# An eighth expert's weights in the shared part, and twelve row numbers ahead of the last stores

## The chip, the cores and the metric

One core of one Trainium2 chip runs the kernel. The metric is the time of one execution on the device in microseconds, the median of several runs. TensorE (PE) does the matrix products and transposes, VectorE (DVE) and ScalarE (ACT) work on tiles, GpSimd (POOL) issues the DMAs that gather and scatter rows, and SyncE (SP) issues nearly all others. Each engine works through its own instructions in order; semaphores tie them together.

## What is computed

Two layers of a gated transformer block on 4 x 512 tokens of 512 numbers. The part that this case is about is the mixture of experts of the first layer, cut down here:

```python
h = relu(einsum('td,ndf->ntf', flat, shared_w1) + shared_b1[:, None, :])   # 2 shared experts
out = flat + einsum('ntf,nfd->td', h, shared_w2) + shared_b2.sum(0)
scores = sigmoid(flat @ centroids.T) + bias
vals, idx = top_k(scores, 4)                        # 4 of 16 experts for each token
gating = zeros_like(scores).at[arange(T)[:, None], idx].set(vals)
gating = gating / clip(gating.sum(-1, keepdims=True), 1e-08)
for w1, b1, w2, b2, g in routed:                    # 16 routed experts, 352 hidden units
    rout += (relu(flat @ w1 + b1) @ w2 + b2) * g[:, None]
x = x + tanh(g_ffn[0]) * (out + rout)
```

Ahead of it stands an expert choice by token number, behind it a cross attention and a lookup of splines.

## The kernel before

`phase_ffn` (lines 860 to 1466) holds the expert choice of the front (class `Front`), the shared experts with the routing, and the routed experts, as one block in which each engine has one program.

**The shared part.** 16 tiles of 128 tokens go through a pipeline of beats, written out by the helper `beats`: a stage with a lag of k does tile b - k in beat b. On SP a beat can hold a load of a tile (`load`), the store of its result (`store`, line 967, lag 7), the turned rows (`turn`) and weights of a routed expert (`early`). Products are made in f16 with a high and a low half of each operand, so the f32 weights of a routed expert (w1 and w2, 704 and 768 KB) are loaded raw (`weights(n)`, lines 982 and 983), ScalarE writes the high halves (`split(n)`, line 1124), VectorE the low halves (`low(n)`, line 1257). `early_beat` says in which beat expert n is split; SP loads it two beats ahead. Before the change that holds for experts 0 to 6 (`EARLY = 7`).

**Where the weights lie.** 16 slots of one expert each. Expert n ends in slot 15 - n; its raw weights lie in slot 13 - n (`raw_at`), so a split overwrites what expert n - 2 had there, and waits for the low halves of n - 2 (semaphore `rolo`, two counts for each expert). The tiles of the front and of the shared part lie in the same memory; `first_slots`, slot 7, is the border between those below it (`near`, and the shared part's own) and those above (`far`), so that in the shared part only the slots from 7 on are free.

**The seam.** When the last tile is routed, VectorE makes a table of the 79 routed tiles, `tab2` (expert and first row of each). SP loads for each tile its 128 row numbers and gates from the list in memory (`entry_load`, line 991: it reads the tile's first row from the table and issues a DMA of 1 KB); POOL needs them to gather the tile's rows (line 1070). `lists_done` loads numbers 0 to 3 in beat 20, ahead of the last three stores. Behind the stores SP waits until the last ones have landed and then loads weights and numbers in turn:

```python
            for n in range(EARLY, direct - 1):
                weights(n)
                first_entries(min(2 * (n - EARLY) + 4, FIRST), min(2 * (n - EARLY) + 6, FIRST))
```

**The routed part.** The helper `pipeline` runs 79 tiles through beats of the same kind. On TensorE a beat b holds the transposes of tile b (`turn`, line 279; they wait for the gather), the second product of tile b - 3 (`rdown`, line 1433) and the first product of tile b - 1 (`rup`, line 1444), which waits for the weights of all experts up to the tile's number (`ready`). ScalarE does in beat b the hidden layer of tile b - 2 (line 1167), the result of tile b - 3 (line 1156) and, where `late_beat` says so, the split of an expert; VectorE copies the transposes of tile b (line 1311), makes the low halves of the hidden layer of tile b - 2 (line 1316) and the low halves of that expert. POOL gathers tile n and adds the result of tile n - 5 to the output (line 1077). From tile 12 on SP loads the row numbers beat by beat (`entries`); in beat 12 the weights of expert 14 stand behind number 12 and ahead of number 13 (`last_weights`), and they wait for the low halves of expert 13. Expert 15 comes in small pieces.

Of the kernel before, what the change touches and what calls it, by code (L numbers as in the profile page):

```python
# [20 lines left out]
NT = TOK // P  # L21
# [4 lines left out]
NS, NR, KR = 2, 16, 4  # L26
# [272 lines left out]
def turn_of(n):  # L299

    return It(n // 2, n % 2)


KEY_FIRST, KEY_LATE = 4, 12
# [553 lines left out]
def phase_ffn(nc, S, sb, ps, a, R, K, shared, routed, wt_at):  # L858
# [7 lines left out]
    W1, W2 = KD * FF, FB * D  # L866
    EW = 2 * (W1 + W2)
    NP = PIECES
    EARLY, FIRST = 7, 12
    direct = NR - 1  # L870
    QW, QBEAT = KD * D, 42
    with ExitStack() as mem:
# [17 lines left out]
        pY = [ps(mem, f"shpY{i}", [P, D]) for i in range(2)]  # L890
        pR = ps(mem, "shpR", [P, D])
        pCw = ps(mem, "shpC", [P, D])
        first_slots = wt_at + (NR - EARLY - 2) * 2 * EW
        near, far = Place(nc, nc.sbuf_base, first_slots), Place(nc, first_slots, nc.sbuf_top)
        front = Front(nc, S, a, R, K, shared, {"b1r": b1r, "bias": bias, "rb1": rb1, "part": part, "vt": vt, "sq": ksq, "ss": kss, "rr": krr}, far, near, pH, pY, pR)
        keys = front.keys
# [37 lines left out]
        def final(n):  # L934

            return (NR - 1 - n) * EW

        def raw_at(n):

            return max(NR - 3 - n, 0) * (EW // 2)  # L940

        q_at, q_raw = final(0), final(1) // 2
        early_beat = {5 + 2 * k: k for k in range(EARLY)}
        late_beat = {n: beat for n, beat in zip(range(EARLY, direct), (3, 4, 5, 7, 8, 9, 10, 12))}
        small_beats = (12, 13, 14, 15)

        def beats(stages, first, last):

            for b in range(first, last):
                for stage, lag, start, stop in stages:  # L950
                    if start <= b - lag < stop:
                        stage(It((b - lag) // 2, (b - lag) % 2))

        LAST = NT + 8
# [3 lines left out]
        def _(e):  # L958
# [16 lines left out]
            def weights(n):  # L975
                at = raw_at(n)
                if n == 0:
                    S.wait(e, "kyv", turn_of(NT - 1))
                if n == EARLY - 2:
                    for p in range(2):  # L980
                        S.wait_moved(e, "kykout", turn_of(NT - 1 - p))
                e.dma_start(raw[:, at:at + W1], a["rw1"][n]).then_inc(S.sem(f"roraw{n}"), 16)
                e.dma_start(raw[:, at + W1:at + W1 + W2], a["rw2"][n]).then_inc(S.sem(f"roraw{n}"), 16)

            def early(it):
                if it.n in early_beat:
                    weights(early_beat[it.n])
# [5 lines left out]
            def first_entries(start, stop):  # L993
                for n in range(start, stop):
                    entry_load(Single(n)).then_inc(S.sem(f"rofirst{n}"), 16)
# [6 lines left out]
            def lists_done(it):  # L1002
# [3 lines left out]
                e.wait_ge(S.sem("shtable"), 2)  # L1006
                first_entries(0, 4)

            def values_out(it):
                keys.store_values(e, KEY_LATE + it.n)  # L1010

            def keys_out(it):
                keys.store(e, KEY_LATE + it.n)
            beats([(lists_done, NT + 4, 0, 1), (load, 0, 0, NT), (store, 7, 0, NT), (turn, 2, 0, NT), (early, -2, 0, LAST), (values_out, 2, 0, NT - KEY_LATE), (keys_out, 7, 0, NT - KEY_LATE)], -2, LAST - 1)
            e.wait_ge(S.sem("shdown"), NT)
            for p in range(2):
                S.wait_moved(e, "shstore", It(NT // 2 - 1, p))
                S.wait_moved(e, "kyvout", turn_of(NT - 1 - p))
            for n in range(EARLY, direct - 1):
                weights(n)  # L1020
                first_entries(min(2 * (n - EARLY) + 4, FIRST), min(2 * (n - EARLY) + 6, FIRST))

            def last_weights(it):
                e.wait_ge(S.sem("rolo"), 2 * (direct - 1))
# [58 lines left out]
        def _(e):  # L1083
# [34 lines left out]
            def split(n):  # L1118
                e.wait_ge(S.sem(f"roraw{n}"), 32)
                if n >= 2:  # L1120
                    e.wait_ge(S.sem("rolo"), 2 * (n - 1))
                to, at = final(n), raw_at(n)
                for o, x, cols in halves:
                    S.done(e.activation(wt[:, to + o:to + o + cols], raw[:, at + x:at + x + cols], ACT.Copy, scale=SW), "rohi")  # L1124
# [1339 lines left out]
```

## Time and profile before

| what | value |
|---|---|
| timed runs | 1178.74, 1182.90, 1183.34 us, median 1182.9 us |
| profiled execution | 1182.79 us, span 1181.0 us |
| mean granted TensorE clock | 0.941 |
| busy: PE, DVE, ACT, POOL | 992.7, 707.4, 672.0, 505.9 us |

The span runs from the first to the last instruction; the rest of an execution's time lies around it. TensorE is busy for 84% of the span. The front and the shared part take up to about 400 us, the routed tiles from there to about 780 us, and the attention and the splines the rest. All times in rows are microseconds from the start of the span.

### The profile page before, as it was taken

The numbers are of one execution on the slowest core, as the hardware profiler recorded it, in microseconds if no ns is written. First come the engines' busy times: TensorE is split into PE (matmuls) and PEld (weight loads), VectorE is DVE, ScalarE is ACT, GpSimd is POOL, SyncE is SP. The second block draws the span as 40 slices with busy tenths as digits, with TensorE's granted clock in tenths as the row PEclk, the third lists the DMA queues.
The fourth block names the chain that finished last, engine by engine and source line by source line (L and its number), as shares of the span: only waits on it lengthen the run. The fifth ranks groups of instructions, "written<-read, shape, count | busy, mean of one in ns | idle before, by whom it ended". The sixth has DMA issues, their size and how long they took to land. (4 is left out here: it accounts for less than half of the span.)

```text
span 1181.0 us, 27955 instructions
## 1 busy us (share of the span) xinstructions
PE 992.7 (84%) x9515; PEld 566.4 (48%) x9516; DVE 707.4 (60%) x1724; ACT 672.0 (57%) x1091; POOL 505.9 (43%) x442
## 2 busy tenths in 40 slices
PE   5888999968999968899999999955899888888840
PEld 2545566455677646677777777732122211111120
DVE  8676755578888446422223222217488787877687
ACT  4655655444554257544445444426677789899950
POOL 1222331156677254555556555521333443433422
PEclk9989999989999989899999999987799989999975
DMA  6534231389995396776676666647799587587211
GB/s 234 176 127 137 82 127 65 135 208 205 210 212 147 122 371 151 153 119 115 118 150 123 112 119 113 120 84 184 139 169 181 141 196 133 114 179 141 69 42 64
DMA packets 183493, 170.87 MB, mean 145 GB/s; under 512 B 137172, under 2 KB 138772, under 8 KB 182484
## 3 DMA queue, kind: packets, MB, share of 16 engines
q1 hardware_dynamic: 155554, 111.62, 37.7%
q0 software_dynamic: 25888, 56.43, 24.6%
q10 hardware_dynamic: 1954, 1.54, 0.4%
q8 instruction: 60, 0.98, 0.4%
q14 instruction: 37, 0.30, 0.1%
HBM read 80.82 MB, written 65.20 MB: 124 GB/s over the span
## 5 line engine op out<-in xcount | busy, mean ns | idle before, releaser
L2017 ACT ACTIVATE sb_atp<-ps_atpS 128x1024 f32<-128x1024 f32 x256 | 242.6, 1037 | 46.3 <-PE ps_atpS L1759 46.3
L1444 PEld LDWEIGHTS ps_shpH<-sb_roxT,sb_rowt 128*128 (+1 forms) x2844 | 169.2, 107 | 20.7 <-DVE sb_roxT L1311 1.8
L1444 PE MATMUL ps_shpH<-sb_roxT,sb_rowt 128*128 128x128 f16 (+1 forms) x2844 | 173.6, 220 | 1.7 <-DVE sb_roxT L1311 1.7
L1433 PE MATMUL ps_shpY<-sb_rowt,sb_rohhl 128*128 (+1 forms) x711 | 170.4, 385 | 1.9 <-DVE sb_rowt L1324 1.5
L1771 PE MATMUL ps_atpO<-sb_atp,sb_atv 128*17 128x512 f32 x1024 | 139.0, 615 | 34.0 <-ACT sb_atp L2017 28.6
L1167 ACT ACTIVATE sb_roh<-ps_shpH,sb_rob 128x128 f32<-128x128 f32 (+1 forms) x237 | 68.8, 361 | 101.7 <-PE ps_shpH L1444 98.5
L1070 POOL DMA_INDIRECT sb_roxg<-xn,sb_roentry x79 | 85.7, 1085 | 93.4 <-DMA sb_roentry<-list 70.7
L1433 PEld LDWEIGHTS ps_shpY<-sb_rowt,sb_rohhl 128*128 128x128 f16 (+1 forms) x711 | 67.4, 99 | 70.1 <-issue 6.4
L1156 ACT ACTIVATE sb_roy<-ps_shpY,sb_roentry 128x512 f32<-128x512 f32 x79 | 54.1, 685 | 80.1 <-PE ps_shpY L1433 74.9
L1058 POOL DMA_INDIRECT list<-sb_shentry,sb_shposb x64 | 73.6, 1150 | 35.2 <-DVE sb_shposb L1239 20.2
L1311 DVE COPY sb_roxT<-ps_shpR 128x1024 f16<-128x1024 f16 x40 | 27.6, 690 | 94.9 <-PE ps_shpR L279 94.9
L1077 POOL DMA_INDIRECT x2a<-sb_roy,sb_roentry x40 | 65.0, 1626 | 41.7 <-ACT sb_roy L1156 39.2
L1077 POOL DMA_INDIRECT x<-sb_roy,sb_roentry x39 | 62.0, 1588 | 46.9 <-ACT sb_roy L1156 45.8
L1759 PE MATMUL ps_atpS<-sb_atq,sb_atk 64*128 64x512 f16 x512 | 80.6, 394 | 0.8 <-ACT sb_atq L2007 0.6
L1311 DVE COPY sb_roxT<-ps_shpC 128x1024 f16<-128x1024 f16 x39 | 26.9, 689 | 81.8 <-PE ps_shpC L279 81.8
L1369 PEld LDWEIGHTS ps_shpH<-sb_shxT,sb_shw 128*128 128x128 f16 (+1 forms) x1152 | 68.4, 109 | 3.3
L1316 DVE TENSOR_TENSOR sb_rohhl<-sb_roh,sb_rohhl 128x384 f16<-128x384 f32 x79 | 44.2, 560 | 42.8 <-ACT sb_rohhl L1172 42.8
L1369 PE MATMUL ps_shpH<-sb_shxT,sb_shw 128*128 128x128 f16 (+1 forms) x1152 | 69.4, 223 | 0.0
L1379 PE MATMUL ps_shpY<-sb_shw,sb_shhh 128*128 128x512 f16 (+1 forms) x192 | 60.7, 399 | 4.8 <-DVE sb_shhl L1244 4.8
L1771 PEld LDWEIGHTS ps_atpO<-sb_atp,sb_atv 128*17 128x17 f32 x1024 | 17.2, 96 | 95.2 <-ACT sb_atp L2017 83.6
L820 PE MATMUL ps_shpY<-sb_ctx,sb_l1hh 128*128 (+1 forms) x152 | 47.2, 393 | 17.9 <-issue 13.2
L1257 DVE SCALAR_TENSOR_TENSOR sb_rowt<-sb_rowt 128x1408 f16<-128x1408 f32 (+1 forms) x30 | 49.4, 1687 | 18.3 <-ACT sb_rowt L1124 18.3
(355 smaller groups left out, 1784.9 us busy)
## 6 DMA issues: line engine op xcount, KB each, us to landing
sb_rowt<-rw SPq DMA_DIRECT2D x15, 768.0 KB, 9.7
sb_rowt<-rw SPq DMA_DIRECT2D x15, 704.0 KB, 6.9
kst<-sb_kykp SPq DMA_DIRECT2D x16, 512.0 KB, 2.9
qst<-sb_quqp SPq DMA_DIRECT2D x12, 512.0 KB, 4.1
vst<-sb_kyvt SPq DMA_DIRECT2D x16, 272.0 KB
sb_atv<-vst SPq DMA_DIRECT2D x32, 136.0 KB, 3.8
sb_stage<-ctxT SPq DMA_DIRECT2D x4, 1024.0 KB, 6.9
sb_shxin<-x SPq DMA_DIRECT2D x16, 256.0 KB, 8.1
```

Source lines behind the costliest of these rows:

```text
L1058: S.moved(e.indirect_dma_start(out=R["list2"], out_offset=bass.IndirectOffsetOnAxis(ap=posb[it.p][:, k:k + 1], axis=0), in_=entry[:, it.n, ...
L1070: S.moved(e.indirect_dma_start(out=xg[it.p][:, :], out_offset=None, in_=R["xn2"], in_offset=bass.IndirectOffsetOnAxis(ap=rentry[:, n, 0:1] ...
L1077: S.moved(e.indirect_dma_start(out=R["x1" if it.p else "x2a"], out_offset=bass.IndirectOffsetOnAxis(ap=rentry[:, n - 5, 0:1], axis=0), in_ ...
L1167: last = e.activation(rh[0:n, f * P:(f + 1) * P], rpH[it.p][0:n, f * P:(f + 1) * P], ACT.Relu, bias=rb1[0:n, bass.ds(ex["bias"] * FB + f, ...
L1311: S.done(v.tensor_copy(rxT[it.p][:, :, :], rpT[it.p]), "roxT")
L1369: last = e.matmul(pH[it.p][s][0:n, f * P:(f + 1) * P], w[:, o:o + n], x[:, k, :], start=j == 0, stop=j == len(terms) - 1)
L1379: last = e.matmul(pY[it.p][:, :], x[0:n, s, k * P:(k + 1) * P], w[0:n, s * W2 + k * D:s * W2 + (k + 1) * D], start=j == 0, stop=j == len(t ...
L1433: last = e.matmul(pY[it.p][:, :], hhl[it.p][0:n, x, k * P:(k + 1) * P], weight(value, 2 * W1 + w + k * D, n, D), start=j == 0, stop=j == l ...
L1444: last = e.matmul(rpH[it.p][0:n, f * P:(f + 1) * P], weight(ex["up"], w + k * FF + f * P, P, n), rxT[it.p][:, x + k, :], start=j % (3 * KD ...
L1759: last = e.matmul(pS[n % 3][:, s * SEQ:(s + 1) * SEQ], k[at][r, j, m * P:(m + 1) * P], q[at][r, j, :], start=True, stop=True)
L1771: last = e.matmul(pO[it.p][32 * i:32 * i + n, :], vv[it.n % 3][:, m, i * n:(i + 1) * n], pr[(it.n * 8 + 2 * m + i // 2) % 6][:, (i % 2) * ...
L2017: S.done(e.activation(pr[n % 6][:, :], pS[n % 3][:, :], ACT.Exp, scale=HD ** -0.5 / SA ** 2), "atexp")
```

## The change

Eight experts instead of seven are loaded and split in the shared part (`EARLY = 8`). The slots are not moved (`SLOTS` is 7, as NR - EARLY - 2 was). The raw weights of the eighth, expert 7, lie in slot 7, where those of expert 6 were, so its load waits for the low halves of expert 6 (`rolo` at 14); and expert 8, which ends in slot 7, waits for the low halves of expert 7 (16 in place of 14). Expert 7 is split in beat 20, and loaded in SP's beat 18. The eight row-number loads 4 to 11 go into SP's beats 21 and 22 (`more_entries`), ahead of the stores of tiles 14 and 15, and out of the loop of the weights. In the routed part seven experts are left to split, 8 to 14, in beats 4, 5, 6, 7, 8, 10, 12 (before, 7 to 14 in beats 3, 4, 5, 7, 8, 9, 10, 12).

```diff
-    EARLY, FIRST = 7, 12
+    EARLY, FIRST = 8, 12
...
-        first_slots = wt_at + (NR - EARLY - 2) * 2 * EW
+        SLOTS = NR - EARLY - 1
+        first_slots = wt_at + SLOTS * 2 * EW
...
-            return max(NR - 3 - n, 0) * (EW // 2)
+            return (SLOTS if n == EARLY - 1 else max(NR - 3 - n, 0)) * (EW // 2)
...
-        early_beat = {5 + 2 * k: k for k in range(EARLY)}
-        late_beat = {n: beat for n, beat in zip(range(EARLY, direct), (3, 4, 5, 7, 8, 9, 10, 12))}
+        early_beat = {5 + 2 * k + (k == EARLY - 1): k for k in range(EARLY)}
+        late_beat = {n: beat for n, beat in zip(range(EARLY, direct), (4, 5, 6, 7, 8, 10, 12))}
...
-                if n == EARLY - 2:
+                if n == EARLY - 1:
+                    e.wait_ge(S.sem("rolo"), 2 * n)
+                if n == EARLY - 3:
...
+            def more_entries(it):
+                first_entries(4 + 4 * it.n, 8 + 4 * it.n)
...
-            beats([(lists_done, NT + 4, 0, 1), (load, 0, 0, NT), (store, 7, 0, NT), (turn, 2, 0, NT), (early, -2, 0, LAST), (values_out, 2, 0, NT - KEY_LATE), (keys_out, 7, 0, NT - KEY_LATE)], -2, LAST - 1)
+            beats([(lists_done, NT + 4, 0, 1), (more_entries, NT + 5, 0, 2), (load, 0, 0, NT), (store, 7, 0, NT), (turn, 2, 0, NT), (early, -2, 0, LAST), (values_out, 2, 0, NT - KEY_LATE), (keys_out, 7, 0, NT - KEY_LATE)], -2, LAST - 1)
...
             for n in range(EARLY, direct - 1):
                 weights(n)
-                first_entries(min(2 * (n - EARLY) + 4, FIRST), min(2 * (n - EARLY) + 6, FIRST))
...
-                    e.wait_ge(S.sem("rolo"), 2 * (n - 1))
+                    e.wait_ge(S.sem("rolo"), 2 * n if n == EARLY else 2 * (n - 1))
```

SP at the seam, before the change: the stores (`x2a<-sb_shxo`), the row numbers (`sb_roentry<-list`, each with the read of the table ahead of it) and the weights (`sb_rowt<-rw`).

```order
L967 DMA x2a<-sb_shxo 128x512 x2
...
L991 DMA sb_roentry<-list 128x2
L967 DMA x2a<-sb_shxo 128x512 x3
L982 DMA sb_rowt<-rw 128x1408
L983 DMA sb_rowt<-rw 128x1536
```

Here numbers 4 and 5 follow behind the three stores and the first expert's weights. The same place with the change, its line numbers those of the changed kernel:

```order
L968 DMA x2a<-sb_shxo 128x512
L985 DMA sb_rowt<-rw 128x1408
L986 DMA sb_rowt<-rw 128x1536
L968 DMA x2a<-sb_shxo 128x512
...
L994 DMA sb_roentry<-list 128x2
L968 DMA x2a<-sb_shxo 128x512
L993 TENSOR_LOAD sb_tab
```

One expert's weights moved in between two earlier stores; and the last two stores, which came at once, have four row numbers ahead of each.

VectorE at the end of the shared part, before the change: the store's operand of a tile (line 1250), the table (1291, 1292), the low halves of the last hidden layer (1244), the last two results.

```order
L1291 CAST sb_tab<-ps_shpC 1x79
L1292 TENSOR_SCALAR sb_tab<-ps_shpC 1x79
L1244 TENSOR_TENSOR sb_shhl<-sb_shh,sb_shhh 128x768
L1249 TENSOR_SCALAR sb_shxs<-sb_shxs,sb_gate 128x512
L1250 SCALAR_TENSOR_TENSOR sb_shxo<-ps_shpY,sb_gate,sb_shxs 128x512
```

Nothing of the routed weights stands there yet. The same place with the change:

```order
L1296 CAST sb_tab<-ps_shpC 1x79
L1297 TENSOR_SCALAR sb_tab<-ps_shpC 1x79
L1262 SCALAR_TENSOR_TENSOR sb_rowt<-sb_rowt 128x1408
L1262 SCALAR_TENSOR_TENSOR sb_rowt<-sb_rowt 128x1536
L1249 TENSOR_TENSOR sb_shhl<-sb_shh,sb_shhh 128x768
```

The low halves of expert 7 now stand between the table and the last hidden layer; on ScalarE its high halves stand ahead of the same hidden layer.

## Rows read from the trace of the kernel before

**Rows 1.** Stages: busy time of each engine in stretches around the seam.

```profile
core 0: us, PE busy (x) PEld busy (x) DVE busy (x) ACT busy (x) POOL busy (x), PEclk, DMA share, GB/s
...
420.00:425.00 5.00, 2.13 (x12) 1.31 (x13) 1.06 (x2) 0.00 (x0) 1.22 (x2) 0.50 0.99 358
425.00:440.00 15.00, 13.97 (x156) 10.04 (x155) 8.81 (x9) 10.89 (x19) 9.96 (x6) 0.91 1.05 373
```

**Rows 2.** Timeline of TensorE: start, duration, engine, line, operands, count, idle before and its releaser.

```profile
407.71 0.61 PE L279 MATMUL ps_shpR<-sb_ident,sb_roxg 128*128 128x128 f16 x8
...
412.56 2.17 PE L1444 MATMUL ps_shpH<-sb_roxT,sb_rowt 128*128 128x128 f16 x36
422.87 1.03 PE L279 MATMUL ps_shpR<-sb_ident,sb_roxg 128*128 128x128 f16 x8 [8.14 <-DMA sb_roxg<-xn,sb_roentry]
423.70 4.05 PE L1433 MATMUL ps_shpY<-sb_rowt,sb_rohhl 128*128 x9
...
429.61 0.61 PE L279 MATMUL ps_shpC<-sb_ident,sb_roxg 128*128 128x128 f16 x8
...
439.61 0.62 PE L279 MATMUL ps_shpC<-sb_ident,sb_roxg 128*128 128x128 f16 x8 [1.03 <-DMA sb_roxg<-xn,sb_roentry]
...
444.50 0.62 PE L279 MATMUL ps_shpR<-sb_ident,sb_roxg 128*128 128x128 f16 x8 [0.32 <-DMA sb_roxg<-xn,sb_roentry]
...
453.32 0.61 PE L279 MATMUL ps_shpR<-sb_ident,sb_roxg 128*128 128x128 f16 x8
...
457.84 0.61 PE L279 MATMUL ps_shpC<-sb_ident,sb_roxg 128*128 128x128 f16 x8
...
473.40 1.03 PE L279 MATMUL ps_shpC<-sb_ident,sb_roxg 128*128 128x128 f16 x8 [6.33 <-DMA sb_roxg<-xn,sb_roentry]
```

**Rows 3.** Timeline of POOL, two gathers of rows.

```profile
415.06 0.94 POOL L1070 DMA_INDIRECT sb_roxg<-xn,sb_roentry  x1 [10.65 <-DMA sb_roentry<-list]
...
470.02 0.98 POOL L1070 DMA_INDIRECT sb_roxg<-xn,sb_roentry  x1 [11.06 <-DMA sb_roentry<-list]
```

**Rows 4.** Timeline of SP: issues of DMAs.

```profile
377.15 5.39 SPq L967 DMA_DIRECT2D x2a<-sb_shxo  x2
394.55 3.76 SPq L991 DMA_DIRECT2D sb_roentry<-list  x4
398.35 5.71 SPq L967 DMA_DIRECT2D x2a<-sb_shxo  x3
...
407.59 0.43 SPq L983 DMA_DIRECT2D sb_rowt<-rw  x1
...
423.55 0.56 SPq L983 DMA_DIRECT2D sb_rowt<-rw  x1
```

**Rows 5.** Timeline of VectorE.

```profile
371.78 3.30 DVE L1257 SCALAR_TENSOR_TENSOR sb_rowt<-sb_rowt 128x1408 f16<-128x1408 f32 x2
...
395.45 0.96 DVE L1244 TENSOR_TENSOR sb_shhl<-sb_shh,sb_shhh 128x768 f16<-128x768 f32 x1 [2.00 <-ACT sb_shhh L1116]
...
402.44 0.49 DVE L1249 TENSOR_SCALAR sb_shxs<-sb_shxs,sb_gate 128x512 f32<-128x512 f32 x1 [3.88 <-DMA x2a<-sb_shxo]
...
433.58 0.55 DVE L1316 TENSOR_TENSOR sb_rohhl<-sb_roh,sb_rohhl 128x384 f16<-128x384 f32 x1
...
458.39 3.29 DVE L1257 SCALAR_TENSOR_TENSOR sb_rowt<-sb_rowt 128x1408 f16<-128x1408 f32 x2 [0.17 <-ACT sb_rowt L1124]
```

**Rows 6.** DMA issues from 406 to 409: KB each, us to landing; expert 7's second load.

```profile
sb_rowt<-rw SPq DMA_DIRECT2D x1, 768.0 KB, 7.1
```

**Rows 7.** Timeline of ScalarE.

```profile
392.90 1.64 ACT L1111 ACTIVATE sb_shh<-ps_shpH,sb_shb 128x128 f32<-128x128 f32 x6 [5.45 <-PE ps_shpH L1369]
...
428.37 2.74 ACT L1124 ACTIVATE sb_rowt<-sb_rowt 128x1408 f16<-128x1408 f32 x2
```

**Rows 8.** DMA issues from 405 to 430: gathers of rows.

```profile
sb_roxg<-xn,sb_roentry POOLq DMA_INDIRECT x3, 8.7
```

**Rows 9.** DMA issues from 423.2 to 424: expert 13's second load.

```profile
sb_rowt<-rw SPq DMA_DIRECT2D x1, 768.0 KB, 22.2
```

## The prediction

> **What bounds the kernel now.** The change touches the seam between the shared experts and the routed tiles, so I looked for lost time on TensorE there: first the stages, then TensorE's timeline, then whoever it waited for. In the stages [rows 1] the reader is to see that TensorE works 2.13 us of the 5 us from 420 to 425, that its granted clock there is 0.50, the lower of its two levels (1.2 of 2.4 GHz), and that the DMA engines are full while this goes on (share 0.99, 358 GB/s; 373 GB/s from 425 to 440).
>
> The timeline [rows 2] says which tile it is. The groups of eight transposes are the starts of the tiles, alternating between two PSUM banks: those at 407.71, 422.87, 429.61, 439.61, 444.50, 453.32, 457.84 and 473.40 belong to tiles 2, 4, 5, 7, 8, 10, 11 and 13. Two stalls stand out: 8.14 us before tile 4 and 6.33 us before tile 13, both for a gather of rows. After the first one the down projection takes 4.05 us at that low clock, and tile 5 starts 6.74 us after tile 4, where tile 11 starts 4.52 us after tile 10. POOL shows why the gathers are late [rows 3]: it waited 10.65 us and 11.06 us for row numbers. And SP shows why those were late [rows 4]: numbers 0 to 3 go out at 394.55, but 4 and 5 only after the last three stores (398.35) and behind the weights of expert 7 (their second load is the one at 407.59), and every later pair behind another two loads, of 768 and 704 KB. Number 13 sits behind the weights of expert 14, which wait for a split. The first stall is what the change addresses; the second keeps its cause.
>
> **The change, part by part.**
>
> *Expert 7's load and split move into the shared part.* Its load goes behind the store at 377.15 [rows 4]. It has to wait for the split of expert 6, done at 371.78 + 3.30 = 375.08 [rows 5], so it doesn't wait. Its second load goes out near 378 and with 7.1 us to landing [rows 6] is there near 385.5. ScalarE has 5.45 us free before the hidden layer at 392.90, so from 387.45, and its half of a split takes 2.74 us [rows 7]: nothing moves. VectorE's half, 3.29 us [rows 5], now stands between the copy of the tile numbers and the row at 395.45 (the low halves of the last hidden layer, which TensorE's last down projection needs). VectorE was idle for 2.00 us there, so this is late by 3.29 - 2.00 = 1.29 us at most. The next thing on VectorE waited 3.88 us for a store and ran at 402.44 [rows 5]; the first routed tile comes behind it. So the 1.29 us are hidden by that wait: cost 0, and 1.3 us if the store had landed early.
>
> *Eight row-number loads go ahead of the last two stores.* Four cost 3.76 us from the first issue to the last [rows 4], some 1.13 us each. The first of the three stores is untouched, so VectorE's wait at 402.44 is, too. The other two come 4.5 and 9.0 us later: 398.35 + 0.35 + 9.0 + 0.7 = 408.4 for the end of the last. Before, expert 7's second load followed the end of the last store (398.35 + 5.71 = 404.06) by 3.53 us. So expert 8's second load goes out near 411.9, where expert 7's went at 407.59 [rows 4]. Nobody but SP itself waits for these stores.
>
> *Tile 4's gather.* Its number is asked for before 403.2 now, so the gather goes when tile 2's transposes are done (407.71 + 0.61 [rows 2]), near 408.5, before any weights. In the crowded stretch the median gather took 8.7 us [rows 8], which would be 417.2; with the queues still empty, as here, I take it to be there by 414.7. That is where the rows before end (412.56 + 2.17) [rows 2], so tile 4 starts at 414.7 instead of 422.9, without the fall of the clock. If nothing else held, tiles would follow at 4.52 us (453.32 to 457.84 [rows 2]): tile 10 at 414.73 + 6 x 4.52 = 441.85, where it was at 453.32. That is 11.5 us, the upper bound of this term; the lower bound is 0, a stall that only moves to other tiles.
>
> *The splits of experts 8 to 14.* They now stand in tiles 4, 5, 6, 7, 8, 10 and 12 of ScalarE and VectorE. Both engines work in order, so a split that waits for its weights holds back the hidden layers behind it. From the landing of an expert to the low halves that TensorE's down projection needs are 428.37 to 433.58 + 0.55 = 5.76 us [rows 5, 7], less 0.45 us of transposes ahead of it: tile n - 2 can't start earlier than 5.3 us after the weights of expert n have landed (n from 8 to 12). When do they land? Before, the first expert landed at 407.59 + 7.1 = 414.7 and the seventh at 423.55 + 22.2 = 445.75 [rows 4, 6, 9]: 31.05 us for six, 5.18 us each. Now the first lands at 411.9 + 7.1 = 419.0 and expert 12 at 419.0 + 4 x 5.18 = 439.7. So tile 10 starts at 439.7 + 5.3 = 445.0 at the earliest. This is later than 441.85, and it decides: the gain is 453.3 - 445.0 = 8.3 us. The crowded tiles of before say nearly the same by another way: 429.61 to 444.50 are 4.96 us a tile [rows 2], which puts tile 10 at 414.7 + 4.5 + 5 x 4.96 = 444.0, a gain of 9.3 us.
>
> *The second stall.* Number 13 still waits for expert 14's weights, and these for the split of 13, which stays in tile 10: it ended at 458.39 + 3.29 = 461.68 [rows 5], 8.4 us after tile 10 started. Expert 13 lands near 444.9 and its split could end 4.7 us later, at 449.6, before 445.0 + 8.4 = 453.4. So it isn't late, tile 13 follows tile 10 by 20.1 us as before, and its 6.33 us stay.
>
> *The sum*: 0 - 8.3 = -8.3 us. The profiled execution took 1182.79 us (span 1181.0), which is 0.1 us below the median of the three timed runs (1182.9), so 1182.79 - 8.3 = **1174.5 us**. Behind tile 13 all is as it was, 8 us earlier.
>
> **The rivals.**
>
> *The stall closes fully (1171.3 us).* If gathers and weights get along, the pace is VectorE's 4.52 us, the gain the 11.5 us from above, and 1182.8 - 11.5 = 1171.3. For it speaks that the change loads one expert less in this stretch, and that tile 10 ran at that pace with a split in it; against it 373 GB/s in the crowded stretch [rows 1], with gathers at 8.7 us. The Trainium skill ("DMA: Bandwidth & Descriptors", Queues, rings and completion order) says that each DMA engine goes round between the queues it has work for, packet by packet, so that a gather on POOL's queue wouldn't have to wait behind weights on SP's. By this rule the time would be near 1171.3. The trace agrees only in part: a gather did get through the crowd, but in 8.7 us [rows 8].
>
> *The stall splits up (1178.9 us).* The waits of 0.5 to 1 us in tiles 6 to 10 become ones that pull the clock down, as at 422.87, where the tile took 429.61 - 422.87 = 6.74 us instead of 4.52. Two such tiles cost 2 x 2.2 = 4.4 us: a gain of 3.9 us, 1178.9. For it: the weights start 4.3 us later than before, and ScalarE reaches the first split sooner. Against it: after the wait of 1.03 us before tile 7 the next tile started 4.89 us later [rows 2], so the clock had held.
>
> *SP is late with the weights (1189.5 us, slower).* All six experts now wait for eight number loads. Tile 10 is 445.0 - 411.9 = 33.1 us behind that second load of expert 8, so the change loses when the load goes out later than 453.3 - 33.1 = 420.2, that is if a number costs over 1.13 + 8.3 / 8 = 2.2 us. At 3 us each it goes out at 411.9 + 8 x 1.87 = 426.9 and tile 10 starts at 460.0, 6.7 us later than before: 1189.5. Against it: the only four numbers that were loaded without a wait took 3.76 us together [rows 4], and the new ones wait for nothing new.
>
> *The change does not do what it says*: something else holds tile 4's gather (POOL's own queue), and nothing is gained, 1183.
>
> **How the numbers follow.** 0.62 for the forecast, 0.14 for the full closing, 0.18 for the stall that splits up, 0.04 for SP being late, 0.02 for no effect. About 0.5% (5.9 us) is what a measurement of this kernel can tell from no change, so faster means below 1177.0: the first two, less a small part of the forecast's own spread, 0.72. Same: the splitting stall, no effect and that part, 0.22. Slower: 0.06. The range runs from 1169.5 (full closing, with an execution a little quicker than the median) to 1180.0 (the splitting stall and the same to the other side).
>
> **What would show it.** Right: expert 7's loads at about 378; tile 4's transposes without a wait near 414.7; expert 8's second load near 411.9; tile 10 at 444 to 446, with short waits for the hidden layers or gathers before it; 6 us still lost before tile 13; from there on the same rows 8 us earlier. Wrong: a stall above 3 us between tiles 4 and 10, a granted clock near 0.5 there, weights of expert 8 that go out after 415, or a last down projection of the shared part that starts over 2 us later and takes the first tile with it.

## The result, and the profile after

| | before | after |
|---|---|---|
| median of 20 runs each, us | 1183.25 (1176.11 to 1188.49) | 1179.29 (1174.11 to 1181.68) |
| ratio | | 0.9964, 95% interval 0.9951 to 0.9978 |
| span of the profiled execution, us | 1181.0 | 1175.3 |
| mean granted clock | 0.941 | 0.948 |

The kernel became faster by 4.3 us (2.6 to 5.8). This is by the ratio; the two medians lie 4.0 us apart. The forecast was 8.3 us. The measured 1179.3 us lies near the slow end of the range, and in the part that the prediction called the same (not below 1177.0, chance 0.22); with 20 runs of each kernel the interval still excludes no change. The rows below show where half of the gain went.

The stages of the kernel after, around the seam and around a later stall:

```profile
core 0: us, PE busy (x) PEld busy (x) DVE busy (x) ACT busy (x) POOL busy (x), PEclk, DMA share, GB/s
410.00:415.00 5.00, 5.00 (x58) 3.62 (x56) 1.79 (x3) 2.66 (x8) 2.61 (x3) 1.00 0.72 228
415.00:420.00 5.00, 5.00 (x58) 3.57 (x57) 0.75 (x2) 2.71 (x4) 2.79 (x3) 1.00 1.02 343
420.00:425.00 5.00, 2.57 (x39) 2.18 (x37) 4.17 (x4) 3.01 (x6) 2.33 (x2) 1.00 1.06 352
425.00:430.00 5.00, 4.81 (x31) 2.57 (x32) 3.04 (x2) 4.42 (x7) 2.37 (x1) 0.66 1.04 363
...
485.00:490.00 5.00, 3.55 (x12) 1.51 (x13) 1.72 (x3) 1.92 (x5) 0.98 (x1) 0.70 0.46 91
```

From 410 to 420, where most of the old stall lay, TensorE is now busy throughout at the full clock. In the stretch from 420 to 425 it works 2.57 us against 2.13 before [rows 1]: there is a new, shorter gap, and behind it, from 425 to 430, the granted clock is 0.66, that is partly on the lower of its two levels. TensorE's timeline after, with the rows that answer to [rows 2] (idle before and its releaser in brackets):

```profile
397.17 0.61 PE L1384 MATMUL ps_shpY<-sb_shw,sb_shhh 128*128 128x512 f16 x2 [0.54 <-DVE sb_shhl L1249]
...
413.60 0.61 PE L279 MATMUL ps_shpR<-sb_ident,sb_roxg 128*128 128x128 f16 x8
...
418.00 0.61 PE L279 MATMUL ps_shpC<-sb_ident,sb_roxg 128*128 128x128 f16 x8
...
425.19 0.74 PE L279 MATMUL ps_shpR<-sb_ident,sb_roxg 128*128 128x128 f16 x8 [2.62 <-DMA sb_roxg<-xn,sb_roentry]
...
446.80 0.61 PE L279 MATMUL ps_shpR<-sb_ident,sb_roxg 128*128 128x128 f16 x8
...
466.10 1.03 PE L279 MATMUL ps_shpC<-sb_ident,sb_roxg 128*128 128x128 f16 x8 [5.26 <-DMA sb_roxg<-xn,sb_roentry]
...
486.45 3.51 PE L1438 MATMUL ps_shpY<-sb_rowt,sb_rohhl 128*128 x9 [3.19 <-DVE sb_rowt L1329]
489.76 2.48 PE L1449 MATMUL ps_shpH<-sb_roxT,sb_rowt 128*128 128x128 f16 x36
492.08 0.61 PE L279 MATMUL ps_shpC<-sb_ident,sb_roxg 128*128 128x128 f16 x8
```

Tile 4 starts at 413.60 without a wait, 9.27 us earlier than before [rows 2]; the first stall is gone. Tile 6 (425.19) waits 2.62 us for its gather, tile 10 (446.80) is 6.52 us earlier, tile 13 (466.10) 7.30 us. Then the lead is halved: the down projection at 486.45 waits 3.19 us for the last small piece of expert 15's weights, runs at a fallen clock, and tile 17 (492.08; 495.87 before) is only 3.79 us earlier. SP's timeline says when the loads went out:

```profile
404.51 3.69 SPq L994 DMA_DIRECT2D sb_roentry<-list  x4
408.24 0.43 SPq L968 DMA_DIRECT2D x2a<-sb_shxo  x1
...
411.78 0.44 SPq L986 DMA_DIRECT2D sb_rowt<-rw  x1
...
417.18 0.46 SPq L986 DMA_DIRECT2D sb_rowt<-rw  x1
447.57 0.37 SPq L994 DMA_DIRECT2D sb_roentry<-list  x1
455.36 0.33 SPq L985 DMA_DIRECT2D sb_rowt<-rw  x1
...
479.84 0.83 SPq L1038 DMA_DIRECT2D sb_ropiece<-rw  x2
```

Expert 8's second load goes out at 411.78, and with no row numbers between them all twelve loads are issued by 417.6. Expert 14's load goes out at 455.36, as soon as VectorE has split expert 13; it was at 461.72 before. ScalarE's timeline shows who waits for these loads:

```profile
418.40 2.75 ACT L1129 ACTIVATE sb_rowt<-sb_rowt 128x1408 f16<-128x1408 f32 x2 [1.52 <-DMA sb_rowt<-rw]
...
425.55 2.75 ACT L1129 ACTIVATE sb_rowt<-sb_rowt 128x1408 f16<-128x1408 f32 x2 [2.50 <-DMA sb_rowt<-rw]
...
431.69 2.75 ACT L1129 ACTIVATE sb_rowt<-sb_rowt 128x1408 f16<-128x1408 f32 x2 [1.50 <-DMA sb_rowt<-rw]
...
436.89 2.75 ACT L1129 ACTIVATE sb_rowt<-sb_rowt 128x1408 f16<-128x1408 f32 x2 [0.55 <-DMA sb_rowt<-rw]
...
441.95 2.75 ACT L1129 ACTIVATE sb_rowt<-sb_rowt 128x1408 f16<-128x1408 f32 x2 [0.42 <-DMA sb_rowt<-rw]
...
450.64 2.74 ACT L1129 ACTIVATE sb_rowt<-sb_rowt 128x1408 f16<-128x1408 f32 x2
...
462.42 2.75 ACT L1129 ACTIVATE sb_rowt<-sb_rowt 128x1408 f16<-128x1408 f32 x2 [2.87 <-DMA sb_rowt<-rw]
...
467.52 0.88 ACT L1155 ACTIVATE sb_rowt<-sb_ropiece 128x352 f16<-128x352 f32 x2 [2.35 <-DVE sb_rowt L1262]
...
485.21 0.52 ACT L1155 ACTIVATE sb_rowt<-sb_ropiece 128x384 f16<-128x384 f32 x1 [2.10 <-DMA sb_ropiece<-rw]
```

The first row is the split of expert 8, the next ones those of 9 to 14, then the first and the last small piece of expert 15. Each split of experts 8 to 12 had to wait for its weights, that of 13 didn't. The last piece was issued at 479.84 or just after and split at 485.21. DMA issues of the gathers of tiles 4, 5, 6 and 7, each from a short stretch around its own issue (at 407.87, 410.56, 414.97 and 419.78); the last column is the time to landing:

```profile
sb_roxg<-xn,sb_roentry POOLq DMA_INDIRECT x1, 4.0
...
sb_roxg<-xn,sb_roentry POOLq DMA_INDIRECT x1, 3.6
...
sb_roxg<-xn,sb_roentry POOLq DMA_INDIRECT x1, 10.2
...
sb_roxg<-xn,sb_roentry POOLq DMA_INDIRECT x1, 9.9
```

The first two were issued ahead of the weights, the other two after they had begun.

### The profile page after: what moved, and what is told of

It reads as the page before. It is cut to its first block and busy times, and to the rows that moved or that the text cites. A ratio compares the mean times of both kernels' runs of the same rounds, so it can differ in the third digit from the quotient of the medians.

```text
span 1175.3 us, 27955 instructions
## 1 busy us (share of the span) xinstructions
PE 989.5 (84%) x9515; PEld 564.6 (48%) x9516; DVE 706.7 (60%) x1724; ACT 672.5 (57%) x1091; POOL 503.9 (43%) x442
## 5 line engine op out<-in xcount | busy, mean ns | idle before, releaser
L810 PE MATMUL ps_shpH<-sb_l1xT,sb_ctx 128*128 128x128 f16 x912 | 60.0, 222 | 0.7 <-issue 0.6
```

The costliest lines, as they stand in the source:

```text
L810: last = e.matmul(self.pP[n % 2][:, f * P:(f + 1) * P], w[:, bass.ds(ex * W + (k * D + f * P), P)], self.xT[n % 2][:, x0 + k, :], start=j ...
```

## The experiments

The executions differ by up to 12 us in when the first routed tile starts, and that is settled mostly ahead of everything that was edited (VectorE's split of expert 5 starts anywhere from 354.87 to 364.85 us). So starts are compared as us behind tile 0 of the same execution. "Load 14" is the issue of expert 14's first load; the ratios are to the kernel before, timed on the same chip.

| run | tile 4 | tile 10 | tile 13 | load 14 | tile 17 | ratio (95% interval) |
|---|---|---|---|---|---|---|
| before | 22.12 | 52.57 | 72.65 | 60.97 | 95.12 | |
| before, again | 22.50 | 52.94 | 71.13 | 61.34 | 97.85 | |
| after | 12.39 | 45.59 | 64.89 | 54.15 | 90.87 | 0.9964 (0.9951 to 0.9978) |
| after, again | 12.41 | 47.04 | 66.04 | 55.16 | 92.94 | 0.9965 (0.9943 to 0.9986) |
| numbers alone | 13.99 | 51.04 | 71.06 | 59.55 | 96.29 | 1.0013 (0.9985 to 1.0042) |
| eighth expert alone | 19.71 | 49.53 | 68.95 | 57.56 | 94.95 | 0.9973 (0.9950 to 0.9996) |
| last pieces later | 12.35 | 45.28 | 65.54 | 53.89 | 90.47 | 0.9949 (0.9922 to 0.9976) |
| numbers 12, 13 early | 12.43 | 47.20 | 60.42 | 55.11 | 92.56 | 0.9954 (0.9930 to 0.9978) |
| half loads 9 to 13 | 12.32 | 42.71 | 60.58 | 50.74 | 83.39 | 0.9909 (0.9882 to 0.9936) |
| expert 13 earlier alone | 12.30 | 46.63 | 68.46 | 52.15 | 89.98 | 0.9940 (0.9917 to 0.9963) |
| expert 13 earlier, 12, 13 early | 12.41 | 47.27 | 62.26 | 51.69 | 87.40 | 0.9898 (0.9873 to 0.9924) |
| four numbers ahead | 14.15 | 43.84 | 64.52 | 53.41 | 86.71 | 0.9939 (0.9917 to 0.9961) |
| both, four numbers | 14.62 | 43.91 | 58.95 | 48.99 | 82.34 | 0.9897 (0.9873 to 0.9922) |
| the same, split 7 behind | 14.10 | 43.87 | 59.08 | 48.81 | 81.99 | 0.9911 (0.9876 to 0.9946) |

**The changed kernel and the kernel before, again.** No edit; a second profile of each.

> The changed kernel again, as it is. It left the kernel before 7.3 us behind at tile 13, and lost 3.35 us of that between tiles 16 and 17, where VectorE waited for the last small piece of expert 15's weights. If that wait belongs to the schedule: it is here again, 2 to 4 us of idle TensorE ahead of the down product before tile 17 and put down to line 1329, and the ratio to the kernel before is 0.995 to 0.998. If it was a chance of that one execution: the idle time there is under 1.6 us as before the change, tile 17 starts by 489.5 us, and the ratio is 0.992 to 0.994. Tiles 4 to 13 should lie within 1 us of the first profile (413.6, 418.0, 446.8 for tile 10, 466.1 for tile 13).

> The kernel before again, for a second profile of it. In its first profile the wait for the last small piece of expert 15 ahead of tile 17 was 1.51 us; in four profiles of the changed kernel and of its variants it was 2.98 to 4.94. If that wait is bound to the schedule of each kernel: about 1.5 us here again, and the changed kernel really loses some 2 to 3 us there. If its length is chance (the landing of a 192 KB piece among gathers): 2.5 to 5 us here too, and then the lead at tile 20 is that of expert 14's load (6.4 us) less only what the clock takes. First stall 7.5 to 8.5 us ahead of tile 4 and second 6 to 6.5 ahead of tile 13 under both.

The changed kernel kept its ratio, though its tile 10 came 1.45 us later behind tile 0 than in the first profile, where within 1 us was expected. Its wait for the last piece came again (4.11 us). But the kernel before has a wait of that length there too. TensorE's timeline in the second profile of before, ahead of tile 17:

```profile
475.58 1.03 PE L279 MATMUL ps_shpC<-sb_ident,sb_roxg 128*128 128x128 f16 x8 [4.44 <-DMA sb_roxg<-xn,sb_roentry]
...
495.83 4.00 PE L1433 MATMUL ps_shpY<-sb_rowt,sb_rohhl 128*128 x9 [4.02 <-DVE sb_rowt L1324]
```

The wait was 1.51 us in the first profile of before and 4.02 us in the second, where the second stall (before tile 13) was 4.44 us instead of 6.33. So it belongs to both kernels, and its length varies from one execution to the next. Mean over two profiles each, the lead behind tile 0 is 71.89 - 65.47 = 6.4 us at tile 13 and 96.49 - 91.91 = 4.6 us at tile 17. The latter fits the 4.3 us of the timing. (Tile 0 itself moves a little with the change; the account of expert 7 below says by how much.)

**Numbers alone: the eight numbers go ahead of the stores, the eighth expert stays in the routed part.**

```diff
+            def more_entries(it):
+                first_entries(4 + 4 * it.n, 8 + 4 * it.n)
...
+ (more_entries, NT + 5, 0, 2)
...
-                first_entries(min(2 * (n - EARLY) + 4, FIRST), min(2 * (n - EARLY) + 6, FIRST))
```

> The kernel before with one part of the change: row numbers of tiles 4 to 11 ahead of the last two stores; the eighth expert's load stays in the routed part, so seven experts (7 to 13) instead of six come in the stream of loads from about 411.8 us on. Theory of the stream (5.2 us of landing per expert sets the tiles behind it): one more expert in it puts tile 10 at 449 to 452 us and tile 13 at 469 to 472, 3 to 5 us behind the changed kernel, ratio 0.998 to 1.001. Rival (the numbers carry the whole gain, the eighth expert is worth nothing): tile 10 at 446 to 448, tile 13 at 466 to 468, ratio 0.994 to 0.998, like the changed kernel. Both expect the first stall gone: tile 4 by 415 us.

Tile 4 came at 13.99, but then TensorE stood still all the same, now two tiles later:

```profile
427.81 4.00 PE L1435 MATMUL ps_shpY<-sb_rowt,sb_rohhl 128*128 x9 [5.76 <-issue]
```

The releaser isn't named; ScalarE's split of expert 7 in the same profile waited 5.94 us for weights until 421.85, and the hidden layers stand behind it. Tile 10 came 4.0 to 5.5 us behind that of the changed kernel (two profiles), as the stream of weights said (3 to 5), and nothing was gained.

**The eighth expert alone.**

```diff
-            def more_entries(it):
-                first_entries(4 + 4 * it.n, 8 + 4 * it.n)
...
                 weights(n)
+                first_entries(min(2 * (n - EARLY) + 4, FIRST), min(2 * (n - EARLY) + 6, FIRST))
```

> The changed kernel without its other part: the eighth expert comes in the shared part, but row numbers 4 to 11 load between the experts' weights as before the change. Theory of the numbers: number 4 lands behind the weights of expert 8 again, so TensorE idles 6 to 9 us ahead of tile 4 (start 421 to 424 us) at a fallen clock behind it, tile 13 comes 0 to 3 us ahead of the kernel before (470.5 to 473.4), ratio 0.998 to 1.001. Rival (the stream alone sets the tiles, the stall only moves the wait): tile 10 by 448 us and tile 13 by 468, ratio 0.994 to 0.997.

The first stall stayed (6.13 us before tile 4) and tile 13 came 3 us earlier than in the mean of the kernel before, tile 17 only 1.5 us. By the profiles both parts of the change are needed: each by itself leaves ScalarE or the gather waiting for the same queue. The timing shows that only for the numbers alone. The ratio here, 0.9973, lies below the theory's band and can't be told from the 0.9964 of the changed kernel; and the profiled execution (1189.3 us) was a long one of its twelve (median 1184.6 us), so its rows may show too little.

**The last two small pieces a tile later.**

```diff
-(small, 0, small_beats[1], small_beats[-1] + 1)
+(small, 0, small_beats[1], small_beats[-1]), (small, 1, small_beats[-1], small_beats[-1] + 1)
...
-(small_ready, 1, direct, NR), (both, 1, 0, N2 + 2), (rup, 1)
+(both, 1, 0, N2 + 2), (small_ready, 1, direct, NR), (rup, 1)
```

> The changed kernel, with the last two small pieces of expert 15 split one tile later on ScalarE and VectorE (behind tile 14's hidden layer instead of ahead of it), and TensorE's wait for the pieces behind the down product instead of ahead of it. Theory (the pieces' late landing holds tile 14's hidden layer and gives back 3.35 us): the down product before tile 17 no longer waits for line 1329, tile 17 starts at 488 to 490 us instead of 492.1, and the kernel is 2 to 3.5 us faster than the changed one: ratio to the kernel before 0.993 to 0.995. Rival (the wait only moves: the up product of tile 15 waits for the same piece as long, or the lead is lost elsewhere up to tile 20): tile 17 at 491 us or later or tile 20 less than 1 us ahead of the changed kernel's, ratio 0.996 to 0.998.

The wait only moved, from the down projection to the up projection behind it (TensorE's timeline):

```profile
492.92 3.69 PE L1449 MATMUL ps_shpH<-sb_roxT,sb_rowt 128*128 128x128 f16 x36 [3.09 <-DVE sb_rowt L1329]
```

Tile 17 came at 90.47, 0.4 us earlier than in the better of the two profiles of the changed kernel. The ratio, 0.9949, lies in the theory's band, but its interval holds that of the changed kernel too. The theory of that run, that the order of two instructions gave the time away, isn't borne out: the piece itself is late.

**Numbers 12 and 13 early.** This tests the recorded reason of the second stall.

```diff
-    EARLY, FIRST = 8, 12
+    EARLY, FIRST = 8, 14
...
-.then_inc(S.sem(f"rofirst{n}"), 16)
+.then_inc(S.sem(f"rofirst{n % 12}"), 16)
...
-e.wait_ge(S.sem(f"rofirst{n}"), 16)
+e.wait_ge(S.sem(f"rofirst{n % 12}"), 16 * (n // 12 + 1))
...
                 weights(n)
+                if n == EARLY:
+                    first_entries(12, FIRST)
```

> The changed kernel with row numbers 12 and 13 loaded behind expert 8's weights too (14 early numbers instead of 12), so that the gather of tile 13 no longer stands behind expert 14's weights. Recorded reason of the second stall (the row numbers): the 5.3 us ahead of tile 13 go, tile 13 starts 4.5 to 5 us behind tile 12, and if nothing else held the tiles the kernel would be 4 to 5 us faster than the changed one, ratio 0.992 to 0.993. Rival (the chain of expert 14's load, its split at 462.4 to 467.1 us and the small pieces of expert 15 behind it bounds the same stretch): ScalarE stands at that split until 468.4 with tile 11's hidden layer behind it, so tiles 14 to 16 come 0 to 3 us earlier and tile 17 not over 1 us earlier, and the wait ahead of tile 17 grows; ratio 0.995 to 0.998.

The recorded reason is right, and its removal is worth nothing alone that these runs can tell. Tile 13 came 4.40 us behind tile 12, without a stall. But tile 15 came at 78.59 (76.80 in the changed kernel), with two waits on the way, and a third stood ahead of tile 17:

```profile
476.31 0.62 PE L279 MATMUL ps_shpR<-sb_ident,sb_roxg 128*128 128x128 f16 x8 [3.16 <-DMA sb_roxg<-xn,sb_roentry]
...
480.57 4.00 PE L1440 MATMUL ps_shpY<-sb_rowt,sb_rohhl 128*128 x9 [3.64 <-issue]
...
495.08 3.73 PE L1440 MATMUL ps_shpY<-sb_rowt,sb_rohhl 128*128 x9 [3.32 <-DVE sb_rowt L1331]
```

Load 14 had not moved, and so tile 17 hadn't either.

**Half loads of experts 9 to 13.** The other half of their columns is left out of the loads; the splits read the loaded half twice.

```diff
-                e.dma_start(raw[:, at:at + W1], a["rw1"][n]).then_inc(S.sem(f"roraw{n}"), 16)
+                w1, w2 = (W1 // 2, W2 // 2) if 9 <= n < direct - 1 else (W1, W2)
+                e.dma_start(raw[:, at:at + w1], a["rw1"][n][:, 0:w1]).then_inc(S.sem(f"roraw{n}"), 16)
...
+            return bcast(raw[:, x:x + cols // 2], [(0, 2), (1, cols // 2)]) if 9 <= n < direct - 1 else raw[:, x:x + cols]
```

> The changed kernel with the loads of experts 9 to 13 cut to half their columns (left out: the other half; the split reads the loaded half twice, so ScalarE and VectorE do as much as before). Theory of the stream (5.2 us of landing per expert set tiles 6 to 10 after the first stall): ScalarE's splits no longer wait for weights, tiles 7 to 11 follow at 4.4 to 4.6 us each, and tile 10 starts 40 to 42.5 us behind tile 0 instead of 45.6; tile 13 some 3 to 4.5 us ahead of the changed kernel's unless its row number stalls it longer. Rival (it is the splits' own time on ScalarE and VectorE and the gathers, not the bytes): tile 10 at 44.5 to 46.5 us behind tile 0 as now.

With half the bytes, ScalarE's splits of 9 to 12 waited 0.37 us at most, tiles 8 to 12 followed at 4.4 to 4.5 us, and tile 10 came at 42.71, 2.9 us earlier than in the better profile of the changed kernel (0.2 us outside the band of the theory). So it is the landing of the weights that sets tile 10, not the splits' own time.

**Expert 13's split a tile earlier, without and with the two numbers.**

```diff
-(4, 5, 6, 7, 8, 10, 12))}
+(4, 5, 6, 7, 8, 9, 11))}
-        small_beats = (12, 13, 14, 15)
+        small_beats = (11, 12, 13, 14)
```

> The changed kernel with expert 13's split at tile 9, expert 14's at 11 and the small pieces at 11 to 14, but with the row numbers 12 and 13 where the changed kernel has them. Number 12 then falls behind expert 14's weights, so the second stall should stand ahead of tile 12 instead of 13, 3 to 6 us of idle TensorE under either theory. Theory of expert 14's chain (the idle time itself costs nothing, since ScalarE stands at expert 14's split in the same stretch): expert 14's load goes out 50.5 to 52.5 us behind tile 0, tile 17 starts 86 to 89 us behind tile 0, ratio to the kernel before 0.988 to 0.992, as in the run that had both edits (0.990). Rival (the late row number has a price of its own): tile 17 at 90 us or more, ratio 0.993 to 0.997.

> The same as the run with row numbers 12 and 13 early, and besides expert 13's split one tile earlier (9 instead of 10), expert 14's 11 instead of 12, and the four pairs of small pieces at tiles 11 to 14 instead of 12 to 15. Theory of expert 14's chain (its load waits for expert 13's split, the pieces of expert 15 for its split): that load goes out 3 to 4.5 us earlier (in the changed kernel 44.0 us behind expert 8's load), the last small piece is split 3 to 4.5 us earlier, tile 17 starts 86 to 88.5 us behind tile 0 instead of 90.9 (92.9 in the second profile), ratio to the kernel before 0.991 to 0.994. Rival (the wait only moves: expert 13's load lands too late for the earlier split, and the tiles 9 to 11 take the time): tile 10 or 11 over 2 us later than in the changed kernel, tile 17 at 90 us or more behind tile 0, ratio 0.996 to 0.999.

Load 14 came at 52.15 and 51.69, as the chain says. With the two numbers early as well, tile 17 came at 87.40, the wait for the last piece was gone, and the ratio was 0.9898. TensorE's timeline there shows one long wait left behind tile 10, where the changed kernel had two:

```profile
476.46 4.00 PE L1440 MATMUL ps_shpY<-sb_rowt,sb_rohhl 128*128 x9 [4.65 <-issue]
```

Without the numbers the stall stood before tile 12, as expected, but tile 17 came only at 89.98 and the ratio was 0.9940: the rival's band. So by this pair of runs the late number does have a price once the chain comes earlier, and the theory that its idle time costs nothing holds at most for the changed kernel's own order. There the chain and the number hide each other: removing the one gives 0.9940, the other 0.9954, both 0.9898. Only the last is clear of the changed kernel's 0.9964.

**Four numbers ahead of the stores instead of eight, without and with the last two edits.**

```diff
-(more_entries, NT + 5, 0, 2)
+(more_entries, NT + 5, 0, 1)
...
                 weights(n)
+                first_entries(min(2 * (n - EARLY) + 8, FIRST), min(2 * (n - EARLY) + 10, FIRST))
```

> The changed kernel with only row numbers 4 to 7 ahead of the last stores; 8 to 11 load behind the weights of experts 8 and 9. Each number takes SyncE 0.93 us, so expert 8's load should go out some 3 to 4 us earlier: 6.5 to 8.5 us behind tile 0 instead of 10.2 to 11.6. Theory of the stream and the chain: the splits of experts 8 to 12, tile 10 (41.5 to 43.5 us behind tile 0 instead of 45.6 to 47.0) and expert 14's load (51 to 52.5 us instead of 54.2 to 55.2) come 2 to 3.5 us earlier, ratio 0.993 to 0.9955. Rival (numbers 8 to 11 are late again and stall tiles 8 to 11, or the loads only start earlier and land no sooner): tile 10 at 45 us or more, ratio 0.996 to 0.999.

> The run with expert 13's split a tile earlier and numbers 12 and 13 early (0.990), with only numbers 4 to 7 ahead of the last stores; 8 to 13 load in twos behind the weights of experts 8, 9 and 10. Theory of the stream and the chain: expert 8's load goes out 6.5 to 8.5 us behind tile 0 instead of 11.5, expert 14's 48 to 50 us instead of 51.7, tile 17 starts at 83.5 to 86 us instead of 87.4, ratio 0.986 to 0.989. Rival (the stream is not what sets expert 13's split, or the numbers between the loads come late): expert 14's load at 51 us or later, ratio 0.990 to 0.993.

Expert 8's load went out 6.73 and 6.68 us behind tile 0 instead of 10.18 and 11.57. Tile 10 came at 43.84 and 43.91, 1.7 to 3.2 us earlier, which is less than the 2 to 3.5 us expected in the first of the two. Ratio 0.9939 for the first. For both together the profile is the best so far: load 14 at 48.99, tile 17 at 82.34. But the ratio, 0.9897, can't be told from the 0.9898 without the four numbers, although tile 17 came 5 us earlier. Whether the timing hides these 5 us (both intervals are some 0.25% to either side, 3 us) or part of them is lost elsewhere stays open. The profiled execution was the fastest of its six (1168.3 us, median 1173.9), that of the run without the four numbers a middling one (1182.9, median 1183.1), so the profiles may show too much. With both edits the kernel beats the changed one, with or without the four numbers; the four numbers alone (0.9939, up to 0.9961) are not clear of it.

**Expert 7's split one beat later.** On top of the last one.

```diff
-        early_beat = {5 + 2 * k + (k == EARLY - 1): k for k in range(EARLY)}
+        early_beat = {5 + 2 * k + 2 * (k == EARLY - 1): k for k in range(EARLY)}
```

> The run with four numbers ahead and expert 13's split a tile earlier (0.990), with expert 7's split one beat later in the shared part: on VectorE it then stands behind the last shared tile's hidden layer instead of ahead of it. In all profiles with an eighth expert in the shared part TensorE waits 0.54 us for that hidden layer (line 1249 in the changed kernel), in those with seven it does not. Theory (the eighth expert's load is not quite hidden, it costs this 0.5 us, up to 1.2 by the distance from expert 5's split to tile 0): the wait goes, tile 0 starts 44.8 to 45.5 us behind VectorE's split of expert 5 instead of 45.9 to 48.2. Rival (the split only delays what finishes the last shared tile, and the store and the first tiles wait for that): tile 0 or tile 2 as late as before or later. The time should be that of the run it is taken from under both, within what can be measured: ratio 0.987 to 0.992.

The 0.54 us wait is gone. Tile 0, however, came 50.4 us behind the split of expert 5, later than in any other profile; it waited 3.01 us for its gather, whose row numbers were late. They have to wait until POOL's last scatter into the list has landed. In the changed kernel that scatter starts at 389.41 and the numbers go out 4.73 us later, and in the other profiles it is 4.72 to 4.94 us; here it starts at 398.41 and the numbers go out 6.72 us later, at 405.13. The moved split takes expert 7's load along, to 391.18 and 391.65, so that its 1.5 MB land among these scatters: the DMA share is 0.69 from 395 to 400, where it is 0.02 from 390 to 395 in the changed kernel. So the lateness is probably the edit's own, through the load and not through the split, though one profile doesn't prove it. The seam behind tile 0 repeats the run before it (tile 17 at 81.99), and the ratio of 0.9911 can't be told from 0.9897.

## Why the prediction was half right

Two steps failed. The gain at tile 10 was sized at 8.3 us and measured 6.5 in the first pair of profiles, and what was to stay unchanged behind tile 13 took back 3.5 us of the lead there. The other steps held, one of them for another reason than it gave.

*Expert 7 in the shared part: cost 0.* Nearly. The loads go out at 376.67 and 377.14, where 378 was expected, and ScalarE's half is hidden. VectorE's half runs at 392.97 and makes the last hidden layer late; TensorE waits 0.54 us for it (397.17, above). The cover was misjudged: not the store hid the rest, as the prediction had it, but TensorE's own last down projection, for which VectorE then waits 2.98 us. The first tile did move: it starts 8.54 and 8.84 us behind VectorE's copy of the table (`sb_tab`, at 392.67 and 394.54) in the two profiles after, and 7.68 and 7.69 us in the two before. Tile 2 has made that good (13.83 and 14.18 us, against 14.64 and 14.52). But leads counted from tile 0 come out about 1 us too large by it: counted from the copy of the table, the mean lead is 5.4 us at tiles 10 and 13 and 3.6 us at tile 17. The 4.3 us of the timing lie between 3.6 and 4.6.

*Eight numbers ahead of the stores.* Right: expert 8's second load went out at 411.78 (forecast 411.9), with 3.69 us from the first to the last issue of four numbers.

*Tile 4's gather.* Right: 413.60 without a wait (forecast 414.7). It landed in 4.0 us.

*The stream of weights sets tile 10.* The bound held, and its size was off: 6.52 us instead of 8.3. The first expert landed at 411.78 + 6.6 = 418.4 (forecast 419.0), but expert 12 only at 441.95, where ScalarE's split of it stopped waiting: 23.55 us for four, 5.89 each instead of 5.18. By the prediction's own rule that gives 441.95 + 5.3 = 447.25; tile 10 started at 446.80, not 445.0. The half loads show that it is the bytes.

The excess lies in the first two of the four: one landing follows the other after 7.15, 6.14, 5.20 and 5.06 us (ScalarE's rows above). The traces show who shared the DMA engines there. Before, from 411 to 420, when tiles stood still for most of the time, SP's queue moved 3.30 MB (367 GB/s) and POOL's 0.13 MB. After, from 418.4 to 430, SP's queue moved 2.88 MB (248 GB/s) and POOL's, with gathers and results of tiles, 1.18 MB. So the 5.18 us were a mean over a stretch that held the standstill which the change removes. That this sharing is the whole excess was not tried in a run of its own.

The Trainium skill ("DMA: Bandwidth & Descriptors", Queues, rings and completion order) says that each engine goes round between its queues packet by packet. The trace agrees: the gather of tile 6 landed while the loads of five experts were still to land. The prediction took from the rule a rival in which gathers get along with weights, 1171.3 us. The trace speaks against that rival: gathers took 3.6 and 4.0 us ahead of the weights and 10.2 and 9.9 us among them, and tile 6 waited 2.62 us for one.

*The second stall stays.* Tile 13 followed tile 10 by 19.30 us (forecast 20.1), a stall of 5.26 us. Its cause, number 13 behind expert 14's weights, is what the run with early numbers removed. What the prediction missed is that ScalarE stands at expert 14's split in the same stretch, so that removing the cause alone gained nothing that the timing can tell.

*"Behind tile 13 all is as it was, 8 us earlier."* This step failed. The lead of 7.30 us at tile 13 was 3.79 at tile 17 and about 4 us from there on. Behind tile 13 stands a chain that the prediction didn't follow: expert 13's split, load 14, its split, and four pairs of small pieces, of which each pair waits until the one before is split. Load 14 came 461.72 - 455.36 = 6.36 us earlier. Rows of SP, ScalarE and TensorE before, for the last pair of pieces and tile 17:

```profile
486.73 0.81 SPq L1033 DMA_DIRECT2D sb_ropiece<-rw  x2
...
490.05 1.14 ACT L1150 ACTIVATE sb_rowt<-sb_ropiece 128x384 f16<-128x384 f32 x2 [1.25 <-DMA sb_ropiece<-rw]
...
491.92 2.10 PE L1433 MATMUL ps_shpY<-sb_rowt,sb_rohhl 128*128 x9 [1.51 <-DVE sb_rowt L1324]
...
495.87 0.61 PE L279 MATMUL ps_shpC<-sb_ident,sb_roxg 128*128 128x128 f16 x8
```

The last pair was issued 6.89 us earlier (486.73 before), but its last piece was split only 5.46 us earlier (490.05 + 1.14 = 491.19 against 485.21 + 0.52), and after 3.19 us of idle time the down projection took 3.51 us instead of 2.10 and the up projection 2.48 instead of 2.17. The second profile of before has the same wait at 4.02 us. So the prediction took for a fixed row what was one short landing. Across all profiles tile 17 comes 32.7 to 37.8 us behind load 14, while load 14 itself lies between 48.8 and 61.3: load 14 and the chain behind it are what move tile 17, and the edits of expert 13's split show it. How much of the 1.8 us by which the lead shrinks in the mean (6.4 to 4.6) belongs to the change and how much to chance, two profiles of each don't settle.

The sum in the first pair of profiles: 8.3 forecast, less 1.8 at tile 10, plus 0.8 at the shorter second stall, less 3.5 at tile 17, is 3.8 us; the timing says 4.3. The spans of the two profiles differ by 5.7 us; the last routed tile starts 4.22 us earlier (766.24 instead of 770.46), and the rest comes behind it, where nothing was changed. The rival with stalls that split up names nearly the measured time (1178.9 against 1179.3), and one of its two tiles did occur: tile 6, with the clock at 0.66 behind it. But the fallen clock isn't what cost the time, since the second profile of the changed kernel has the same wait before tile 6 (2.66 us) and its transposes of 0.62 us at the full clock there, and still no earlier tile 10.

## What to carry to other kernels

Follow a gain to the next chain of loads that waits for splits, not to the next visible stall: a stall of TensorE beside an engine that stands at a wait of its own can be worth next to nothing until both are moved. Before a row of one profile is carried over to the next kernel as fixed, look at a second profile of the same kernel, above all where the row is the landing of a transfer among others. And when executions differ ahead of the change, compare distances from a mark inside each profile, not times from its start.

## What the runs showed of the hardware that was not expected

A gather of 128 rows landed in 3.6 to 4.0 us while the weights' queue was empty, and in 8.0 to 10.2 us while the loads of the weights were under way, at a DMA share of 1.02 to 1.06, though it goes by another queue. The last pair of small pieces, 192 KB each, took 3.3 us to land in the first profile of before, and in the changed kernel the second of the two was split 5.4 us after their issue. With an expert's load among them, the small scatters into the list let the row numbers go 6.72 us behind the last one instead of 4.72 to 4.94. Tile 0 started anywhere from 400.75 to 413.08 us in 14 executions of programs that hardly differ up to there.
